# Sums of row groups 1, 3 and 5 in the final stage: from VectorE to TensorE and ScalarE

### What does this kernel compute?

```python
h = h + attn(layernorm(h))
# _L0_ffn_ref: two of eight experts per row, weighted, then
out = (out - mu) * rsqrt(var + 1e-5)          # mean and variance over the 256 columns
out = out * ln_gamma + ln_beta
h = h + out                                   # the result, 32 x 114 x 256, f32
```

### What does the change do?

For groups 1, 3 and 5 VectorE stops after the product with `ln_gamma`. TensorE multiplies the residual rows, and then the product, with the identity, both into one bank of PSUM, so that the bank holds their sum: two halves of 512 columns per group, two f32 matmuls for each. ScalarE copies each half over the residual rows and issues the group's stores. It does so four groups behind its normalization: group 1 after normalizing group 5, group 3 after group 7, group 5 right behind, and only then its half of group 7. To stay within the number of semaphores two others are shared (`cls_ready`, `tb`), with the same waits.

```diff
+        PE_SUMS = (1, 3, 5)
+        sum_bank = lambda k, half: bank[(k * 2 + half) % 4][0:SEQ, :]
+        dve_sums = lambda g: len([k for k in range(g) if k not in PE_SUMS])
...
         def store_rows(eng, g):
-            eng.wait_ge(y_done, g + 1)
+            if g in PE_SUMS:
+                eng.wait_ge(y_moved, PE_SUMS.index(g) + 1)
+            else:
+                eng.wait_ge(y_done, dve_sums(g) + 1)
...
         # ScalarE
             load_rows(act, range(1, GROUPS, 2))
+            def move_sum(k):
+                g = PE_SUMS[k]
+                for half in range(2):
+                    act.wait_ge(y_summed, 2 * k + half + 1)
+                    first = g * GB + half * (GB // 2)
+                    i = act.activation(h_all[:, first:first + GB // 2, :],
+                                       sum_bank(k, half).rearrange("p (k d) -> p k d", k=GB // 2), ACT.Copy)
+                i.then_inc(y_moved, 1)
+                store_rows(act, g)
+
+            SUM_LAG = 4
             for g in range(GROUPS):
...
                 i.then_inc(y_normed, 1)
-                if g % 2 == 1 and g >= 3:
-                    store_rows(act, g - 2)
+                if g - SUM_LAG in PE_SUMS:
+                    move_sum(PE_SUMS.index(g - SUM_LAG))
+            move_sum(2)
             store_half(act, 0)
...
         # TensorE, behind the last expert block
+            pe.wait_ge(h2b, BATCH)
+            for k, g in enumerate(PE_SUMS):
+                pe.wait_ge(y_gained, g + 1)
+                wait(pe, y_moved, k - 1)
+                for half in range(2):
+                    first = g * GB + half * (GB // 2)
+                    pe.matmul(sum_bank(k, half), ident[0:SEQ, 0:SEQ],
+                              h_all[:, first:first + GB // 2, :].rearrange("p k d -> p (k d)"), start=True, stop=False)
+                    pe.matmul(sum_bank(k, half), ident[0:SEQ, 0:SEQ],
+                              y_n[g][:, half * (GB // 2):(half + 1) * (GB // 2), :].rearrange("p k d -> p (k d)"),
+                              start=False, stop=True).then_inc(y_summed, 1)
...
         # VectorE, row_gain(g)
                 dve.tensor_tensor(y_n[g], y_n[g], ffn_s[0:SEQ, 0:1, :].broadcast_to([SEQ, GB, D]), ALU.mult)\
                     .then_inc(y_gained, 1)
+                if g in PE_SUMS:
+                    return
```

More of the change, by code:

```diff
@@ L470, in build @@
         posb_ready = sem("posb_ready")
-        cls_ready = sem("cls_ready")
         pat_mm = sem("pat_mm")
@@ L501, in build @@
         x_sent = [sem(f"x_sent{k}") for k in range(ROW_SETS)]
-        cnt_mm, tb, tbl_ready, pad_ready, pad_sent, spare_sent = (
-            sem("cnt_mm"), sem("tb"), sem("tbl_ready"), sem("pad_ready"), sem("pad_sent"), sem("spare_sent"))
+        cnt_mm, tbl_ready, pad_ready, pad_sent, spare_sent = (
+            sem("cnt_mm"), sem("tbl_ready"), sem("pad_ready"), sem("pad_sent"), sem("spare_sent"))
         x_in = [sem(f"x_in{k}") for k in range(2)]
@@ L517, in build @@
             sem("y_gained"), sem("y_done"), sem("out_sent"))
+        y_summed, y_moved = sem("y_summed"), sem("y_moved")
+        PE_SUMS = (1, 3, 5)
+        sum_bank = lambda k, half: bank[(k * 2 + half) % 4][0:SEQ, :]
+        dve_sums = lambda g: len([k for k in range(g) if k not in PE_SUMS])
         SML = lambda at_, *_: sml[:, at_:at_ + 1]
@@ L618, in store_half @@
         def store_half(eng, half):
-            eng.wait_ge(y_done, GROUPS + half)
+            eng.wait_ge(y_done, dve_sums(GROUPS - 1) + half + 1)
             first = (GROUPS - 1) * GB + half * (GB // 2)
@@ L652, in _ @@
                         .then_inc(seq_stored[i % 2], 16)
-            sp.wait_ge(cls_ready, 1)
+            sp.wait_ge(posb_ready, 2)
             sp.dma_start(seq_b[:, 0, :], cls_s).then_inc(seq_stored[1], 16)
@@ L1682, in _ @@
             dve.tensor_tensor(posb, posb, tokb, ALU.add).then_inc(posb_ready, 1)
-            dve.tensor_tensor(cls_s, cls_s, pos0, ALU.add).then_inc(cls_ready, 1)
+            dve.tensor_tensor(cls_s, cls_s, pos0, ALU.add).then_inc(posb_ready, 1)
             dve.wait_ge(posb_ready, 1)
@@ L2081, in _ @@
             ROUND = 1.5 * 2.0 ** 23
-            c = Chain(dve, tb, 13, 0)
+            c = Chain(dve, m_seq, 13, 0)
+            c.base = 22 * GROUPS
             dve.wait_ge(cnt_mm, 1)
```

### What does the profiler show before the change?

How to read it: one execution, slowest core, us unless ns; L and a number is a source line. 1 busy time by engine, 2 the same in 40 slices (tenths; PEclk the granted TensorE clock), 3 DMA queues, 4 the chain that set the end, 5 groups by cost and what they waited for, 6 DMA issues and landing times.

```text
span 1078.6 us, 22303 instructions
## 1 busy us (share of the span) xinstructions
PE 931.0 (86%) x5934; PEld 820.6 (76%) x5934; DVE 853.4 (79%) x2084; ACT 711.0 (66%) x1661; POOL 700.2 (65%) x761
## 2 busy tenths in 40 slices
PE   4877999999999999999889874199999999999900
PEld 3777998999999999999667653178878887887800
DVE  1565999999999999999768776477778787787748
ACT  0465876878888877766688865056666666666624
POOL 4534887687767876898716767546665666566646
PEclk8998999999999999999999985599999999999965
DMA  9542002000100000022058326323333333333364
GB/s 272 153 141 76 2 1 70 1 2 2 69 1 2 1 26 1 12 60 59 27 168 296 90 63 215 100 41 55 52 53 51 53 54 50 54 51 54 42 152 139
DMA packets 54769, 75.76 MB, mean 70 GB/s; under 512 B 9366, under 2 KB 46996, under 8 KB 52630
## 3 DMA queue, kind: packets, MB, share of 16 engines
q1 hardware_dynamic: 32926, 49.47, 15.1%
q0 software_dynamic: 16640, 18.53, 10.5%
q10 hardware_dynamic: 5112, 6.59, 2.3%
HBM read 45.38 MB, written 29.14 MB: 69 GB/s over the span
## 4 chain that ended last, share of the span: by engine, by line
PE 69%; DVE 8%; POOL 8%; DMA 5%; issue 4%; ACT 3%; SPq 2%; POOLq 0%; DVEq 0%; ACTq 0%
PE bank L1339 17%; PE bank L1403 8%; PE bank L1633 6%; PE bank L1642 5%; PE bank L1641 4%; PE bank L1659 3%; PE bank L1636 3%; PE bank L1661 3%; PE bank L1660 3%; PE bank L1648 3%; POOL xrows L1232 2%; DMA xtok<-in_tok_emb,tokens_s 2%; PE bank L1387 2%; SPq L567 1%; POOL xtok L1102 1%
## 5 line engine op out<-in xcount | busy, mean ns | idle before, releaser
L1806 DVE SCALAR_TENSOR_TENSOR arena_b<-bank,sml,arena_b 128x304 f32<-128x304 f32 (+2 forms) x384 | 194.1, 522 | 13.9 <-ACT arena_b L809 10.9
L1339 PE MATMUL bank<-xt_hi,w_hi 128*128 128x308 f32 x512 | 163.3, 319 | 4.4 <-DVE arena_b L1806 2.9
L1339 PE MATMUL bank<-x_low,w_hi 128*128 128x308 f32 x512 | 157.2, 307 | 0.0
L1339 PE MATMUL bank<-xt_hi,w_lo 128*128 128x308 f32 x512 | 156.9, 306 | 0.0
L2130 DVE TENSOR_TENSOR wd_half_a<-arena_b,wd_half_a 128x256 fp32r<-128x256 f32 x128 | 111.8, 912 | 43.8 <-ACT wd_half_c L1039 39.0
L1134 POOL TENSOR_TENSOR y_lo<-arena_b,y_hi 128x308 fp32r<-128x308 f32 x128 | 109.0, 862 | 32.6 <-ACT y_hi L833 32.4
L1140 POOL TENSOR_TENSOR u_halves<-arena_b,u_halves 128x308 fp32r<-128x308 f32 x128 | 107.0, 851 | 35.7 <-ACT arena_b L821 35.5
L1269 POOL TENSOR_TENSOR wd_half_b<-arena_b,wd_half_b 128x256 fp32r<-128x256 f32 x64 | 46.9, 733 | 126.9 <-ACT wd_half_b L1039 126.9
L1262 POOL DMA_INDIRECT yrows<-arena_a,dest_i x64 | 99.9, 1561 | 13.6 <-issue 10.4
L1339 PEld LDWEIGHTS bank<-xt_hi,w_hi 128*128 128x128 f32 x512 | 98.0, 191 | 8.3 <-DVE arena_b L1806 6.2
L1232 POOL DMA_INDIRECT xrows<-arena_b,slot_i x64 | 77.8, 1215 | 33.1 <-issue 22.6
(11 more groups left out here) (231 smaller groups left out, 2979.6 us busy)
## 6 DMA issues: line engine op xcount, KB each, us to landing
arena_b<-xrows SPq DMA_DIRECT2D x64, 129.5 KB, 2.1
wg_raw<-in_w_gate SPq DMA_DIRECT2D x4, 1024.0 KB, 7.1
yrows<-arena_b SPq DMA_DIRECT2D x1, 3648.0 KB, 18.6
h_all<-seq SPq DMA_DIRECT2D x8, 448.0 KB
w_raw<-in_w_in SPq DMA_DIRECT2D x3, 1024.0 KB, 5.0
arena_b<-in_w_down SPq DMA_DIRECT2D x3, 1024.0 KB, 8.4
wu_raw<-in_w_up SPq DMA_DIRECT2D x2, 1024.0 KB, 7.8
wu_s<-in_w_up SPq DMA_DIRECT2D x2, 1024.0 KB, 8.0
```

The costliest lines, as they stand in the source:

```text
L1339: mm = pe.matmul(out_, in_half(w, layer, d, slice(c * P, (c + 1) * P)), x[:, d, :], start=(k == 0), stop=(k == len(pairs) - 1))
L1806: dve.scalar_tensor_tensor(acc[:, :, back_:TXT], x[:, :, 0:TXT - back_], conv_w(s // GROUPS, c, tap), acc[:, :, back_:TXT], ALU.mult, ALU. ...
```

### How fast was the old version?

| what | us |
|---|---|
| median of 3 runs (1078.7 to 1081.11) | 1080.64 |
| the profiled execution: its time / its span | 1080.46 / 1078.6 |
| first load of the final stage issued | 1037.68 |
| first statistics on VectorE | 1041.12 |
| last sum on VectorE ended (1074.02 + 1.29) | 1075.31 |
| last stores issued by ScalarE's queue: from, for | 1074.74, 0.70 |
| last stores issued by SyncE's queue: from, for | 1075.34, 0.73 |

### Faster or slower?

Run time stayed within half a per cent, up by 0.21%.

The changed kernel took 1082.7 us (median of 10 runs, 1079.8 to 1083.82) against 1079.72 us for the kernel before (10 runs, the three of the table ahead among them, 1077.75 to 1081.3). The two medians differ by 2.98 us; the estimate from the runs that comes with an interval is a ratio of 1.0021 (95% interval 1.0011 to 1.0031), slower by 1.2 to 3.3 us, and the text goes by it. The profiled execution took 1082.66 us, with a span of 1080.8 us (before: 1080.46 and 1078.6).

A forecast was written before the change was run, and what follows sets the result against it. The prediction took VectorE and GpSimd together to bound the final stage. VectorE's last sum would come about 2.2 us earlier, but ScalarE's tail and later stores would leave about 0.8 us of gain: 1079.8 us, range 1077.6 to 1082.0.

The forecast's parts named there:

- Three sums less on VectorE: Final stage: 3.7 us off VectorE, GpSimd steps beside the first two shrink 0.94 us each; last group's chain starts 2.4 us earlier.
- The move of group 1: ScalarE, between normalizations of groups 5 and 6: two copies and a store, about 2 us, hold up group 6's product.
- ScalarE's tail: After the last normalization near 1070.5: about 2 x 1.3 us copies, 3 x 0.7 us issues, to about 1075.4 against 1076.07.
- a little later: End of the kernel: some 1.9 MB of stores fall into the last 8 us and land later, leaving about 0.8 us gain.
- TensorE was to be ready before ScalarE asks: Final stage: four f32 matmuls per group, 4 to 7 us; third group summed near 1070, before ScalarE asks.
- the strongest way to the other side: TensorE stays at half clock, last sum only near 1075, stores bunch: about 1083 us; slower by over 0.2% given 0.17.

### Why was the prediction wrong?

The forecast was 1079.8 us, a gain of 0.8 us, in a range up to 1082.0. Measured were 1082.7 us against 1079.72, slower by 0.21% (0.11% to 0.31%). The main cause: ScalarE's copies of groups 3 and 5 stand behind its last normalization. Before, the stores of these two groups were issued from 1063.06 and from 1070.66 us; now they were issued from 1072.98 and from 1074.88, and ScalarE's half of group 7 behind them. The DMA engines were nearly idle from 1072.3 to 1074 us, and then had 1.4 MB (three groups of 114 x 1024 x 4 bytes, 467 KB each) to move at some 280 GB/s, which filled the time up to 1079 us. From the end of the last normalization to the end of the span it took 8.8 us in place of 5.9, while that normalization ended only 1.0 us earlier in the final stage (36.3 us after the stage's first load in place of 37.3). With group 3's copy moved into a wait of 2.6 us that ScalarE had ahead of its last normalization, the profiled final stage took 43.1 us as before the change, against 45.1 us in the changed kernel; its runs, 0.14% (0.03% to 0.25%) slower than the kernel before, do not confirm it.

- **Three sums less on VectorE were to start the last group's chain 2.4 us earlier. This step failed.** With those sums left out and nothing put in their place, the last normalization ended 36.8 us after the stage's first load; three kernels that make all sums on VectorE show 36.5, 37.1 and 37.3. So the gain is a fraction of a microsecond, no more than their scatter. The forecast took off one held GpSimd step for each of the first two sums and left the others as they were (2 x 0.94 = 1.9 us; its 2.4 is rather the time of two sums, 2 x 1.23). But a GpSimd group took 3.96 us with and without the sums: it met two VectorE operations of 1.2 us in either case, since VectorE, without the sum, brings its next product forward onto a later step of the same group. The saved time became VectorE's wait for the last normalization, 2.23 us in place of 0.97.
- Under the Trainium skill, "SBUF — State Buffer", "Who interferes with whom", a VectorE instruction with two inputs in SBUF contends with a GpSimd instruction that reads SBUF, the contention is an exclusive lock, and the order of issue decides which of the two waits. The trace agrees: GpSimd steps that take 0.20 to 0.24 us alone took 1.17 to 1.23 us when they started just behind a product or a sum, and ended within 0.1 us of its end. A product holds GpSimd as a sum does, which is what the forecast left out.
- **The move of group 1 was to hold up group 6. It did not.** Its two copies and its stores took 1.8 us of ScalarE (1063.22 to 1065.06), but ScalarE would have waited there in any case: group 6's normalization began at 1065.20, when GpSimd's last step for it had ended at 1065.17. A copy in a wait is free; the copies behind the last normalization are not.
- **ScalarE's tail was to end near 1075.4 us. Its length was nearly right, in part by luck, and its start was not.** The forecast put 4.9 us between the last normalization (1070.5) and the last issue, though its terms add up to 4.7: 2.6 us of copies and 2.1 of issues. Measured were 5.2: 2.1 us of copies and 3.0 of issues, so that one term was too long and the other too short. It began at 1071.99 in place of 1070.5, by the first error. The issues were longer because the last pair took 1.57 us; with three quarters of the bytes of groups 3 and 5 left out it took 0.76.
- **The stores were to land "a little later". This term was mis-sized.** The end came 3.6 us after the last issue in place of 2.5. When the stores of groups 3 and 5 sent a quarter of their bytes, with every copy and issue in place, the time from the last normalization to the end fell by 1.9 us in the profile. The forecast's own figures left a gain of 0.7 us at most (1076.07 - 1075.4) ahead of this term, not the 0.8 that it gave after it. With the stores of all moved groups issued by SyncE the stage was only 0.4 us shorter, as the same transfers had still to be made. On this the Trainium skill says the same, in "DMA: Bandwidth & Descriptors", "Issuing engines are not separate DMA queues": all issuers feed the same 16 DMA engines, and a second issuer saves only the time of the issue.
- **Late stores alone do not cost.** In the kernel before, with the stores of group 3 put behind the last normalization beside those of group 5, the time was the same (ratio 1.0003, 0.9992 to 1.0014): without a copy to wait for, they were issued from 1070.09 us on, beside that normalization, and the transfers of four groups ended near 1077.2 us.
- **TensorE was to be ready before ScalarE asks, and the strongest way to the other side was that it would not be. This part held.** The first group took 6.2 us, mostly at the half clock; the next two took 3.7 us each at the full clock, and the last sum was ready at 1069.96 us, 3.8 us before ScalarE copied it. That the named rival's 1083 us lies near the measured 1082.7 is chance: the time came out on that side by another way.
- The two shared semaphores are no part of it: with only them left of the change the ratio was 0.9998 (0.9988 to 1.0007).

What stays open: the kernel with group 3 copied earlier had a final stage as short as before the change, and yet its runs were 0.14% (1.5 us) slower (0.03% to 0.25%); the one with fewer bytes had a stage 0.6 us longer than before, and runs 1.6 us slower. Each kernel has one profile, and the start of the final stage scatters by 3.5 us, more than the whole effect. So the profiles show what lengthened the final stage by 2.0 us; that this is all of the measured loss is not shown.

### What carries over to other kernels?

Work taken off an engine that blocks its neighbour is worth only what the neighbour gets free: before crediting it, slide the remaining operations forward and see which of the neighbour's steps they hit next. When the last stage ends in stores, sum the bytes that cannot start before a given point, divide by the rate at which the stores ran, and put copies that release stores into waits that lie earlier, not behind the last computation.

### What did the runs show of the hardware?

- An issue is not of fixed length. Most issues of these stores took 0.33 to 0.37 us each; the last one in the changed kernel took 1.21 us, and with SyncE as the issuer its last two took 1.30 and 0.92 us, while the DMA engines were full. With three quarters of the bytes of groups 3 and 5 left out, ScalarE's last two took 0.35 and 0.38 us. Full DMA engines alone do not stretch an issue: in the kernel before with ScalarE's stores late, the last four took 0.33 to 0.39 us with the DMA engines at a share of 1.05. What decides is not shown. The durations of the changed kernel's last stores (minimum, median, maximum ns):

```profile
L630 SPq DMA_DIRECT2D out<-h_all x2: 325/344/362, 1074.6 to 1075.0; - x2
L630 ACTq DMA_DIRECT2D out<-h_all x2: 332/771/1210, 1075.7 to 1076.0; - x2
```

- ScalarE's issues run beside its own computation: a store that is written behind four normalizations was issued 0.01 us after the first of them began (1070.09 against 1070.08), unless it waits for a copy made by the same engine. The other way round a copy waited for the issues written ahead of it: in the changed kernel group 5's copies began at 1073.76, just behind group 3's issues, which ended at 1073.71; with these issues on SyncE all four copies ran in a row, in 2.02 us.
- TensorE's granted clock was 0.50 while it made the first group's sums from 1054.6 us, rose before 1060, and stayed at the full level through two pauses of 1.4 us or less; it fell in the window from 1073 to 1074, with the last matmul ended at 1069.96:

```profile
1056.00:1058.00 2.00, 2.00 (x3) 0.63 (x2) 1.97 (x3) 0.72 (x2) 1.90 (x2) 0.50 0.00 0
1058.00:1060.00 2.00, 2.00 (x4) 0.80 (x3) 2.00 (x10) 1.35 (x3) 1.75 (x4) 0.54 0.33 97
1060.00:1062.00 2.00, 1.68 (x4) 0.46 (x4) 2.00 (x5) 0.76 (x2) 1.84 (x3) 1.00 0.44 137
```
